# A graph network's edge sums: half of the gathers by indirect DMA, and the softmax sum in f32

### Which function is being tuned?

```python
def _sage_mean(x, src, dst, W_self, W_neigh, b, n_nodes):      # layer 1, called twice
    deg = jax.ops.segment_sum(jnp.ones((src.shape[0],), x.dtype), dst, num_segments=n_nodes)
    agg = jax.ops.segment_sum(x[src], dst, num_segments=n_nodes)
    h_neigh = agg / jnp.maximum(deg, 1.0)[:, None]
    return x @ W_self + h_neigh @ W_neigh + b
...
def _L3_gnn_ref(soft_label, e, src, dst):                      # layer 4
    logits = e[:, 0]
    seg_max = jax.ops.segment_max(logits, dst, num_segments=N)
    ex = jnp.exp(logits - seg_max[dst])
    seg_sum = jax.ops.segment_sum(ex, dst, num_segments=N)
    a = ex / seg_sum[dst]
    msg = soft_label[src] * a[:, None]
    return jax.nn.elu(jax.ops.segment_sum(msg, dst, num_segments=N))
...
h = jnp.maximum(_layernorm(x, axis=-1), 0.0)
x = x + _L0_gnn_ref(h, src, dst, ...)
... layers 2 and 3 ...
h = jnp.maximum(_layernorm(x, axis=-1), 0.0)
return x + _L3_gnn_ref(h, edge_weight1, src, dst)
```

### What does the change do?

In `neighbour_sums` every second unit's source rows are no longer gathered by matmuls: the node rows are written to DRAM at the start, ScalarE stages the unit's row numbers, and GpSimd brings the rows with one indirect DMA a chunk straight into the tile that the adds read. A new function, `softmax_sums`, takes the place of `weighted_sums` in the last sum: half of its units are brought in the same way, as f32 rows of 49 values, the other half are gathered by matmuls and put together to f32 rows by ScalarE and VectorE; VectorE builds f32 one-hot matrices that hold the edge's weight in place of the one, and each chunk is added by one f32 matmul of 49 columns. The softmax function's parts that are left out below are those of `neighbour_sums` with its own names.

```diff
+def load_places(s, pe, row):
+    pe.reg_load(s.unit_regs[BLOCK_WORDS:ROW], s.table[0:1, bass.ds(row * ROW + BLOCK_WORDS, CHUNK_WORDS)])
+HANDS = 3
...
 def neighbour_sums(nc, s, d, name):
...
-        msg = [sb(f"msg{b}", [P, UN, WIDE], BF16) for b in range(3)]
+        msg = [sb(f"msg{j}", [P, UN, WIDE], BF16) for j in range(HANDS)]
+        brought = [sb(f"brought{j}", [P, UN, WIDE], BF16) for j in range(HANDS)]
+        stage = [sb(f"stage{j}", [P, UN], I32) for j in range(HANDS)]
+        source = sb("source", [P, SLOTS], I32)
-        rows = [ctx.enter_context(nc.psum_tensor(f"{name}_rows{b}", [P, 512], F32)) for b in range(3)]
+        rows = [ctx.enter_context(nc.psum_tensor(f"{name}_rows{j}", [P, 512], F32)) for j in range(HANDS)]
...
+                sp.dma_start(node_rows(d.xp_rows, 0, P, 0, TILES), s.xp[:, :, :]).then_inc(s_nodes, 16)
                 bring_table(sp, s, d.tab_sum, s_tab)
...
+            @block.gpsimd
+            def _(pool):
+                pool.wait_ge(s_nodes, 16)
+                pool.sem_inc(s_go, 1)
+                with pool.Fori(0, TURNS) as i:
+                    for j in range(HANDS):
+                        pool.wait_ge(s_staged[j], i + 1)
+                        pool.sem_inc(s_go, 1)
+                        for c in range(UN):
+                            pool.indirect_dma_start(brought[j][:, c, :], None, d.xp_rows,
+                                                    bass.IndirectOffsetOnAxis(ap=stage[j][:, c:c + 1], axis=0)).then_inc(s_brought[j], 16)
...
                 def gather(i, ahead, u):
-                    b, h = u % 3, u // 3
+                    j, b, h = u // 2, u % 3, u // 3
                     load_row(s, pe, i * 6 + (ahead * 6 + u))
-                    if b == 0:
-                        pe.wait_ge(s_hot_t, i * 2 + (ahead * 2 + h + 3))
-                    pe.wait_ge(s_msg, i * 6 + (ahead * 6 + u + 1))
+                    pe.wait_ge(s_hot_t, i * 2 + (ahead * 2 + h + 3))
+                    pe.wait_ge(s_msg, i * 3 + (ahead * 3 + j + 1))
                     for c in range(UN):
                         for q in range(Q):
-                            last = pe.matmul(rows[b][:, c * WIDE:(c + 1) * WIDE], hot_t[h][q][:, b * UN + c, :],
+                            last = pe.matmul(rows[j][:, c * WIDE:(c + 1) * WIDE], hot_t[h][q][:, b * UN + c, :],
                                              s.xp[:, bass.ds(tile_at(s, pe, c * Q + q), 1), :], start=q == 0, stop=q == Q - 1)
                     last.then_inc(s_rows, 1)
                 def add(i, u):
...
-                    b, h = u % 3, u // 3
+                    j, b, h = u // 2, u % 3, u // 3
                     if b == 0:
                         pe.wait_ge(s_hot_d, i * 2 + (h + 1))
-                    pe.wait_ge(s_msg, i * 6 + (u + 4))
+                    if u % 2:
+                        pe.wait_ge(s_brought[j], i * (16 * UN) + 16 * UN)
+                    else:
+                        pe.wait_ge(s_msg, i * 3 + (j + 4))
+                    given = brought[j] if u % 2 else msg[j]
                     for c in range(UN):
                         place = place_at(s, pe, BLOCK_WORDS + c)
-                        pe.matmul(acc[:, bass.ds(place, PITCH)], hot_d[h][:, b * UN + c, :], msg[b][:, c, 0:PITCH],
+                        pe.matmul(acc[:, bass.ds(place, PITCH)], hot_d[h][:, b * UN + c, :], given[:, c, 0:PITCH],
                                   start=False, stop=False, skip_group_check=True)
-                        last = pe.matmul(acc[:, bass.ds(place + F1, F1)], hot_d[h][:, b * UN + c, :], msg[b][:, c, PITCH:WIDE],
+                        last = pe.matmul(acc[:, bass.ds(place + F1, F1)], hot_d[h][:, b * UN + c, :], given[:, c, PITCH:WIDE],
                                          start=False, stop=False, skip_group_check=True)
                     last.then_inc(s_added, 1)
                 def turn(i, final):
                     for u in range(6):
-                        if final and u > 3:
-                            load_row(s, pe, i * 6 + (u + 2))
+                        if u % 2 or (final and u > 3):
+                            load_places(s, pe, i * 6 + (u + 2))
                         else:
                             gather(i, (u + 2) // 6, (u + 2) % 6)
                         add(i, u)
...
-                pe.sem_inc(s_rows, 6)
+                pe.sem_inc(s_rows, 3)
                 open_sums(pe, s, acc)
                 pe.wait_ge(s_tab, 16)
                 gather(0, 0, 0)
-                gather(0, 0, 1)
                 with pe.Fori(0, TURNS - 1) as i:
                     turn(i, False)
                 turn(TURNS - 1, True)
...
+                def stage_rows(i, ahead, j):
+                    act.wait_ge(s_added, i * 6 + (ahead * 6 + 2 * j + 2))
+                    act.copy(stage[j][:, :], source[:, bass.ds(i * TURN + (ahead * TURN + (2 * j + 1) * UN), UN)]).then_inc(s_staged[j], 1)
+                def turn(i, final):
+                    for j in range(HANDS):
+                        act.wait_ge(s_rows, i * 3 + (j + 4))
+                        act.wait_ge(s_added, i * 6 + (2 * j + 1))
+                        act.copy(msg[j][:, :, :], rows[j][:, 0:UN * WIDE].rearrange("p (c w) -> p c w", w=WIDE)).then_inc(s_msg, 1)
+                        if j == 0:
+                            stage_rows(i, 0, 2)
+                        elif not final:
+                            stage_rows(i, 1, j - 1)
                 act.sem_inc(s_msg, 3)
-                with act.Fori(0, TURNS) as i:
-                    for u in range(6):
-                        b = u % 3
-                        act.wait_ge(s_rows, i * 6 + (u + 7))
-                        act.wait_ge(s_added, i * 6 + (u + 4))
-                        act.copy(msg[b][:, :, :], rows[b][:, 0:UN * WIDE].rearrange("p (c w) -> p c w", w=WIDE)).then_inc(s_msg, 1)
+                act.wait_ge(s_source, 1)
+                stage_rows(0, 0, 0)
+                stage_rows(0, 0, 1)
+                with act.Fori(0, TURNS - 1) as i:
+                    turn(i, False)
+                turn(TURNS - 1, True)
...
+                steps.done(dve.tensor_copy(source[:, :], s.edge[:, :, REL]))
+                dve.tensor_scalar(source[:, :], source[:, :], 3, None, ALU.logical_shift_right).then_inc(s_source, 1)
...
-                        dve.wait_ge(s_rows, i * 6 + (h * 3 + 3))
+                        dve.wait_ge(s_rows, i * 3 + (h + 2))
...
+def softmax_sums(nc, s, d, name):
...
+        hot_w = [sb(f"hot_w{h}", [P, HALF, P]) for h in range(2)]
+        low = [sb(f"low{j}", [P, UN, F1]) for j in range(HANDS)]
+        full = [sb(f"full{j}", [P, UN, F1]) for j in range(HANDS)]
+        brought = [sb(f"brought{j}", [P, UN, F1]) for j in range(HANDS)]
+        stage = [sb(f"stage{j}", [P, UN], I32) for j in range(HANDS)]
+        source = sb("source", [P, SLOTS], I32)
...
+        rows = [ctx.enter_context(nc.psum_tensor(f"{name}_rows{j}", [P, 512], F32)) for j in range(HANDS)]
...
+            def _(sp):
+                nodes = node_rows(d.h_rows, 0, P, 0, TILES)
+                sp.dma_start(nodes[:, :, 0:F], s.h[:, :, :]).then_inc(s_nodes, 16)
+                sp.dma_start(nodes[:, :, F], s.ones[:, 0:TILES]).then_inc(s_nodes, 16)
+                bring_table(sp, s, d.tab_sum, s_tab)
...
+                            pool.indirect_dma_start(brought[j][:, c, :], None, d.h_rows,
+                                                    bass.IndirectOffsetOnAxis(ap=stage[j][:, c:c + 1], axis=0)).then_inc(s_brought[j], 16)
...
+                def add(i, u):
+                    j, b, h = u // 2, u % 3, u // 3
+                    if b == 0:
+                        pe.wait_ge(s_hot_w, i * 2 + (h + 1))
+                    if u % 2:
+                        pe.wait_ge(s_brought[j], i * (16 * UN) + 16 * UN)
+                    else:
+                        pe.wait_ge(s_full, i * 3 + (j + 4))
+                    given = brought[j] if u % 2 else full[j]
+                    for c in range(UN):
+                        last = pe.matmul(acc[:, bass.ds(place_at(s, pe, BLOCK_WORDS + c), F1)], hot_w[h][:, b * UN + c, :], given[:, c, :],
+                                         start=False, stop=False, skip_group_check=True)
+                    last.then_inc(s_added, 1)
...
+                        act.copy(low[j][:, :, :], part(j, 2)).then_inc(s_low, 1)
...
+                def weighted(i, ahead, u):
+                    b, h = u % 3, u // 3
+                    if b == 0:
+                        dve.wait_ge(s_added, i * 6 + (ahead * 6 + h * 3 + 3))
+                    for c in range(UN):
+                        k = i * TURN + (ahead * TURN + u * UN + c)
+                        last = dve.tensor_scalar(hot_w[h][:, b * UN + c, :], s.iota[:, :], s.edge[:, bass.ds(k, 1), LANE_D],
+                                                 s.ex[:, bass.ds(k, 1)], ALU.is_equal, ALU.mult)
+                    if b == 2:
```

(168 more changed lines are left out.)

### What did one profiled run look like?

One profiled execution on the slowest core, in us unless ns is written; L12 is line 12 of the kernel. 1 busy time (PEld: TensorE's weight loads), 2 busy tenths in 40 slices (PEclk: granted clock), 3 DMA queues, 4 the chain that ended last, 5 costly groups with the idle time before them and its releaser, 6 DMA issues. The chain is left out here.

```text
span 7938.5 us, 148009 instructions
## 1 busy us (share of the span) xinstructions
PE 4851.7 (61%) x31049; PEld 3522.4 (44%) x31055; DVE 3921.8 (49%) x13804; ACT 2074.7 (26%) x6254; POOL 2656.4 (33%) x3473
## 2 busy tenths in 40 slices
PE   2777772666665666666666666544666666566665
PEld 1454541444444444444555555433444444344443
DVE  6444441222222222222677787756566666655555
ACT  0222220111111111111455555432222222222222
POOL 0677772000000000000677777643333333222222
PEclk9655565555555555555555555555555555555555
DMA  7111118111110111110566666795111111011110
GB/s 186 38 39 38 38 39 48 33 34 34 33 34 26 34 34 34 33 34 21 133 150 152 150 154 150 134 101 77 53 52 52 52 52 52 29 33 33 34 33 28
DMA packets 712894, 500.23 MB, mean 63 GB/s; under 512 B 438088, under 2 KB 623889, under 8 KB 712721
## 3 DMA queue, kind: packets, MB, share of 16 engines
q1 hardware_dynamic: 582354, 444.58, 21.0%
q0 software_dynamic: 62464, 51.45, 5.5%
q10 hardware_dynamic: 68036, 3.70, 1.0%
HBM read 407.93 MB, written 91.12 MB: 63 GB/s over the span
## 5 line engine op out<-in xcount | busy, mean ns | idle before, releaser
L1429 POOL DMA_INDIRECT rels_rows<-table_r,rels_stage x1134 | 1142.2, 1007 | 3038.6 <-ACT rels_stage L1476 2704.2
L887 PE MATMUL sum_rows<-xp,sum_hot_t 128*128 x4536 | 745.2, 303 | 829.8 <-issue 820.8
L949 DVE TENSOR_SCALAR sum_hot_d<-iota_b,edge 128x128 bf16<-128x128 bf16 x2268 | 397.5, 249 | 1498.1 <-PE sum_acc L900 1498.1
L887 PEld LDWEIGHTS sum_rows<-xp,sum_hot_t 128*128 128x128 bf16 x4536 | 471.7, 104 | 1042.4 <-issue 919.5
L1022 PE MATMUL sum_acc<-sum_msg,sum_hot_e 128*128 128x98 bf16 x3402 | 872.4, 260 | 13.9 <-issue 5.9
L747 POOL DMA_INDIRECT sorted<-sort_edge,sort_at x816 | 782.8, 959 | 279.9 <-issue 246.5
L930 ACT CAST sum_msg<-sum_rows 128x441 bf16<-128x441 f32 x756 | 400.9, 530 | 1818.7 <-PE sum_rows L887 1818.7
L1452 PE MATMUL rels_acc<-rels_scaled,rels_hot_d 128*128 128x48 f32 x2268 | 527.7, 416 | 488.4 <-ACT rels_scaled L1488 457.8
L1024 PE MATMUL sum_acc<-sum_msg,sum_hot_e 128*128 128x49 bf16 x3402 | 747.8, 220 | 0.0
L1452 PEld LDWEIGHTS rels_acc<-rels_scaled,rels_hot_d 128*128 128x128 f32 x2268 | 498.0, 329 | 518.2 <-issue 518.2
L1010 PE MATMUL sum_rows<-xp,sum_hot_t 128*128 x2268 | 373.5, 303 | 418.2 <-DVE sum_full L1146 258.5
(11 more groups left out here) (339 smaller groups left out, 8393.5 us busy)
## 6 DMA issues: line engine op xcount, KB each, us to landing
sum_keys<-lane_row SPq DMA_DIRECT2D x504, 288.0 KB
rels_weights<-weight_row SPq DMA_DIRECT2D x189, 384.0 KB
rels_keys_s<-lane_row SPq DMA_DIRECT2D x189, 192.0 KB
rels_keys_d<-lane_row SPq DMA_DIRECT2D x189, 192.0 KB
sorted<-sentinel SPq DMA_DIRECT2D x9, 3528.0 KB
gates<-rels_gate_out SPq DMA_DIRECT2D x189, 147.0 KB
sum_full<-gates SPq DMA_DIRECT2D x378, 73.5 KB
rels_gate<-sorted SPq DMA_DIRECT2D x189, 144.0 KB
```

The source lines that it names most:

```text
L887: last = pe.matmul(rows[b][:, c * WIDE:(c + 1) * WIDE], hot_t[h][q][:, b * UN + c, :], s.xp[:, bass.ds(tile_at(s, pe, c * Q + q), 1), :], ...
L949: last = dve.tensor_scalar(hot_d[h][:, c, :], s.iota_b[:, :], s.edge[:, bass.ds(i * TURN + (h * HALF + c), 1), LANE_D], None, ALU.is_equal)
L1429: pool.indirect_dma_start(rows[h][:, u, :], None, d.table_r, bass.IndirectOffsetOnAxis(ap=stage[h][:, u:u + 1], axis=0)).then_inc(s_rows[h ...
```

### How fast was the old version?

| what | before |
|---|---|
| time, median of 2 runs | 7959.91 us (7957.36 to 7962.47) |
| the profiled execution: its time / its span | 7940.28 us / 7938.5 us |
| mean granted TensorE clock | 0.527 of full speed |
| TensorE matmul / weight load busy | 4851.7 us (61%) / 3522.4 us (44%) |
| VectorE / ScalarE / GpSimd busy | 3921.8 us (49%) / 2074.7 us (26%) / 2656.4 us (33%) |
| DMA queue q1: packets, share of 16 engines' span | 582,354, 21.0% (46 ns a packet) |

### What did the forecast say?

The prediction took TensorE to pace both neighbour sums and the softmax sum. From 7960 us it subtracted 390 for the two neighbour sums and 210 for the softmax sum, giving 7360 us, with a range of 7170 to 7590.

### Did it help?

New time over old: 0.911, so faster.

The changed kernel takes 7250.97 us (median of 2 runs, 7250.31 to 7251.63) against 7959.91 us: a ratio of 0.911, with a 95% interval of 0.907 to 0.915.

What follows compares the result with a forecast made beforehand.

Steps and rivals of the forecast that it cites:

- The main cause: Neighbour and softmax sums: TensorE paces them, at 2.91 and 2.96 us a unit; fewer gather matmuls save 390 and 210 us.
- the unit without a gather keeps 1.8 us: Neighbour sums: adds (0.8 us) and issue gap stay, so a pair takes 4.7 instead of 5.8 us, saving about 210 a sum.
- a startup of 15: Start of each neighbour sum: writing 3,200 node rows to DRAM costs 9 us, estimated 15 with the table load behind it.
- a little shorter: Neighbour sums, unit without gather: TensorE's issue gap of roughly 1 us shrinks slightly because only four words are loaded.
- 0.9 us of gaps: Softmax sum, per pair: gaps left beside one 0.97 us gather and two 1.4 us adds, giving 4.65 instead of 5.9 us.
- f32 adds hide the load: Softmax sum: adds grow from 0.8 to 1.4 us a unit but should hide much of the issue gap; 0.18 us wait seen.
- 25 were forecast: Start of the softmax sum: 25 us of startup for 6,400 packets, cutting its saving from 235 to 210 us.
- A floor near 4 us: GpSimd: three indirect DMAs, 0.94 plus 0.31 us each, take 3.75 us of a 4.7 us pair; fits narrowly.
- The way it could have ended slower: Three sums: indirect DMAs stretch to 2.2 us, a pair takes 6.6, each sum loses about 140, total 8380; slower: 0.03.

### Why was the prediction right, and where its terms were off?

**The main cause.** TensorE's own stream, register loads and matmuls in one line, paced all three sums, and the change takes work out of that stream: 212 and 213 us in the two neighbour sums (1104 to 892, 1104 to 890) and 325 us in the softmax sum (1109 to 784), less up to 54 us that an untouched phase lost. The prediction named the cause and forecast 7360 us with a range of 7170 to 7590; 7251 is inside, 109 us lower than the likeliest case. The three sums gained 750 us where 600 were forecast; the loss that nobody forecast hid a part of that.

**The neighbour sums: right, in part by luck, as two misses cancel.** The step was that the unit without a gather keeps 1.8 us, so that a pair of units (one gathered by matmuls, one brought by GpSimd) falls from 5.8 to 4.7 us and a sum gains 210 before a startup of 15. The sums came to 4.72 us a pair on average. But the bulk of the sum ran at about 4.5, and its last seventh at more than 5. The parts were measured one at a time; if they simply add, the 212 us of the first sum are made up like this:

- With the whole table row loaded for every unit, the neighbour sums grew by 78 and 80 us. The short load of the unit without a gather is worth that much: 0.333 us for 4 words against 0.849 for 12. The prediction called the gap ahead of such a unit "a little shorter"; it fell from about 1.1 to about 0.5 us.
- Writing the node rows costs 9 us (1113 against 1104 us in the kernel before with the writes alone). The estimate was 15 us.
- The empty slots cost 27 us. The chunks at the end of the list hold no edges, and all 128 reads of such a DMA went to one DRAM row. With their row numbers spread over 128 rows, the first neighbour sum fell to 865 us. The prediction did not have this term.
- The rest, 212 - 78 + 9 + 27 = 170 us or 0.90 us a pair, is the gather that is gone. From a gather's first matmul to the first add behind it the trace shows 0.91 us.

The Trainium skill's page "DMA: Bandwidth & Descriptors", section "Latency and other measured facts", gives a `tensor_load` a floor of about 600 ns. The trace differs: a load of four words took 0.333 us, and the measurement decides.

**The softmax sum: mechanism right, size off.** The step was 0.97 us of gather, two f32 adds of 1.4 and 0.9 us of gaps, 4.65 us a pair, 210 us saved. Measured were 3.78 us in the bulk and 325 us. The failing term is the 0.9 us of gaps: in the bulk the trace shows 0.91 + 1.31 + 1.4 = 3.6 us from gather to gather and 0.1 to 0.2 us beside it. That f32 adds hide the load was read rightly from the relation sum, but of some 2.2 us of gaps a pair (two of 1.1) the sum still counted 0.9. In the bulk of this sum the 12-word load started 1.1 us (median) before the last f32 add ahead of it had ended; in the kernel before it started at most 0.1 us before the last bf16 add had ended. With 3.78 in place of 5.87 us, 189 pairs would save 395 us; the empty slots (50 us) and the writing of the rows (14 us, where 25 were forecast) bring that to 331, close to the 325 measured.

With all gathers of this sum done by matmuls again and only the f32 adds kept, the sum took 977 us: 132 us of the 325 come from the f32 adds, though each is slower than the two bf16 matmuls that it replaces, and 193 from GpSimd's half. That run also leaves out the splitting of the messages into three parts; the 132 us are put down to the covered load because, in the kernel before, VectorE's rebuilding was done at least 0.47 us before the table load ended, at each of 290 gathers. No run has the f32 adds with the splitting, so the trace alone decides this. The cover is partial: with 12 words loaded for every unit this sum grew by 64 us, so that much of the 193 is the short load's, and the trace showed it as a wider spacing of adds that read as busy.

The Trainium skill's page "FP8 and Floating Point Precision", section "TensorE Precision Notes", says that true FP32 takes four passes through the array. The trace agrees in kind: in the bulk an f32 matmul of 49 columns took 0.44 us (1.31 us for three) and a bf16 one 0.13 us; the passes themselves are not in it.

**GpSimd as the floor: right in size, but it does not set the pace.** "A floor near 4 us" is three times 0.95 + 0.30 = 3.75 us, and in the bulk GpSimd waits for its row numbers for only 14 of 400 us. With a third of its DMAs left out in the softmax sum, however, the pair fell only from 3.78 to 3.71 us. TensorE sets the pace, GpSimd stands just behind it; by these figures another cut on TensorE's side alone would gain almost nothing, which no run tried.

**What the prediction left out.** The relation sum, not a line of which was changed, lost 54 us between the two profiled executions, from 1665 to 1719. In the kernel before, the two new DRAM tensors and the writes to them, which nobody read, slowed it to 1713 us, so they are enough. Writing is not needed for it: the softmax sum's tensor is written only after the relation sum, and in a kernel without that tensor (the softmax sum all by matmuls) the relation sum took 1688 us. With both tensors declared behind all others it took 1692. In the traces, what grew is VectorE's wait for the weight rows that a DMA brings: 322 us before, 366 in the changed kernel, 338 with the tensors declared last.

How large the loss is, and how much of it the order of declaration makes up, stays open. The 1665 us come from an execution of 7940 us, where the median is 7960, and no other trace of the kernel before was kept. By the medians, the tensors and the writes cost that kernel 61 us; 33 of these are the writes at the starts of the three sums, which leaves an estimate of 28 us for the relation sum. By which addresses it loses time, and why, was not tried.

**The way it could have ended slower.** The indirect DMAs were to stretch to 2.2 us under VectorE and the key broadcasts. No row of the kernel before gave the 2.2 us, and it did not happen: they took 0.95 us each on average, against 1.01 in the relation sum before. In the slow last sevenths they took no longer; there TensorE waits for the landing of the rows. This line is the wait in the last 160 us of the softmax sum (us in total, times, longest):

```profile
PE sum_acc L1296 <- DMA sum_brought<-h_rows,sum_stage: 31.7, 28, 3.1
```

### What carries over to other kernels?

An idle time that ends in "issue" is not a constant: look up what the queue does in it. Here it was a register load, 0.849 us for 12 words and 0.333 us for 4, so that loading only the words that a step needs gained 78 us a sum, and matmuls that are longer but fewer covered part of the rest. When rows are gathered by index, give empty slots different rows: 128 reads of one row took 50 us from one sum alone. And time the phases that were not changed as well: a new DRAM tensor can cost more in another phase (1719 us with the softmax sum's tensor, 1688 without) than its writes do in its own (14 us).

### What did the runs show of the hardware that was not expected?

- Indirect DMAs whose 128 reads all go to one DRAM row keep the DMA engines busy 0.92 of the time at 54 GB/s; the same DMAs over 128 rows take 0.33 at 73 GB/s. GpSimd's own 0.95 us an issue stays the same.
- Two unread DRAM tensors of some 1.6 MB and their writes slowed another phase, in which the DMA engines are busy 0.7 of the time, from 1665 to 1713 us between two traces (by the medians an estimate of 28 us), with the same instructions and the same granted clock. One of them, which is written only later, was worth 31 us by itself (1719 against 1688).
- TensorE's register load took 0.333 us for 4 words and 0.849 us for 12. It started at most 0.1 us before the last of a unit's bf16 adds had ended, but 0.7 us (4 words) to 1.1 us (12 words, median) before the last of a unit's f32 adds had.
